# The value products of the first attention stage in 512 columns for four heads at once

### What is the reference?

```python
def _cross_attention(q_in, kv_in, wq, bq, wk, bk, wv, bv, wo, bo, bias_k, bias_v):
    qh = (q_in @ wq + bq).reshape(b, q_len, H, K)
    kh = (kv_in @ wk + bk).reshape(b, t, H, K)
    vh = (kv_in @ wv + bv).reshape(b, t, H, K)
    kh = jnp.concatenate([kh, jnp.broadcast_to(bias_k, (b, 1, H, K))], axis=1)
    vh = jnp.concatenate([vh, jnp.broadcast_to(bias_v, (b, 1, H, K))], axis=1)
    logits = jnp.einsum('bqhk,bthk->bhqt', qh, kh) / scale
    weights = jax.nn.softmax(logits, axis=-1)
    ctx = jnp.einsum('bhqt,bthk->bqhk', weights, vh).reshape(b, q_len, H * K)
    return ctx @ wo + bo

h = _layer_norm(x, ln1_scale, ln1_offset)
x = x + _cross_attention(h, xf_1, ...)        # xf_1 and xf_2 are the context
h = _layer_norm(x, ln2_scale, ln2_offset)
x = x + _cross_attention(h, xf_2, ...)
h = _layer_norm(x, ln_mlp_scale, ln_mlp_offset)
x = x + gelu(h @ w_fc1 + b_fc1) @ w_fc2 + b_fc2
```

### What does the change do?

The value weights of two pairs of heads are brought together: one product has 512 columns (four heads) in place of 256 (two heads), and fills one whole PSUM bank for each of the four tiles of 128 tokens. The products run only in the steps of even pairs, for that pair and the next one; steps of odd pairs have none. The four banks are the two of the keys and the two of the scores. The values of the later pair wait in the part of the arena where the raw context was (`late_values`). A pack now holds query, key and output weights and one half (128 rows) of the four heads' value weights; the other half lies in the pack in front and stays in `W[1]`, split by `split_half`. The first loads have five pieces, one of them that half (`raw_ahead`), in the order key, value half, other value half, query, output. The bias rows are loaded for two pairs at once. VectorE adds the bias in eight operations of 256 columns in an even step, in place of two of 512 columns in each step. For the second and third norm the normalized tiles are made a step later, behind `dve_heads`, in place of at the end of the step.

```diff
-        FIRST = (1, 2, 0, 3)
+
+
+        FIRST = (1, 3, None, 0, 2)
...
-        vraw = arena[:, ARENA - 4 * D:ARENA - 2 * D]
-        vdiff = [arena[:, ARENA - (2 - b) * D:ARENA - (1 - b) * D] for b in range(2)]
+        vraw = arena[:, ARENA - 6 * D:ARENA - 2 * D]
+        vdiff = arena[:, ARENA - 2 * D:ARENA]
+        v_high, v_half = semaphore("v_high"), semaphore("v_half")
...
-        def pair_bias(e, n):
-
-            e.wait_ge(s_vb, n * 16 + 16)
+        def pair_bias(e, m):
+
+            e.wait_ge(s_vb, m * 16 + 16)
+            wait(e, a_ve, m * 16)
+            src = vraw.rearrange("p (h b d) -> p h b d", h=2, b=2)
+            e.tensor_tensor(cut(vdiff, 2), src[:, :, 0, :], src[:, :, 1, :], ALU.subtract).then_inc(v_diff.sem, 1)
...
+        def split_half(e, n):
+
+            a = quarter(F_PIECES - 1)
+            e.wait_ge(s_raw, n * 16)
+            e.wait_ge(a_V, n // 2 * 16 + 16)
+            e.tensor_copy(W[1][0][:, a], raw[:, a]).then_inc(v_high, 1)
+            e.wait_ge(v_high, n // 2 + 1)
+            e.tensor_tensor(W[1][1][:, a], raw[:, a], W[1][0][:, a].bitcast(F32), ALU.subtract).then_inc(v_half, 1)
...
+        def first_place(i):
+
+            if FIRST[i] is None:
+                return raw_ahead, [w[:, quarter(F_PIECES - 1)] for w in W[1]]
+            return raw[:, quarter(FIRST[i])], [w[:, quarter(FIRST[i])] for w in W[0]]
...
             first(1)
+            first(2)
             e.dma_start(cols[:, :], cols_in[:, :]).then_inc(s_cols, 16)
             e.dma_start(vraw, vb_in[0, :].partition_broadcast(P)).then_inc(s_vb, 16)
-            first(2)
+            first(3)
             chunk_x(1)
             chunk_ctx(1)
-            first(3)
+            first(4)
...
+            def dve_tiles(self, e, c, l):
+                self.dve_half(e, c, l)
+                self.dve_x_b(e, c, l)
+
             def dve_x_a(self, e, c, l=0):
                 self.dve_newton(e, c, l)
+                self.dve_half(e, c, l)
+
+            def dve_half(self, e, c, l):
...
+        BV = (0, 1, *BS)
...
+            e.wait_ge(a_ve, values_done(t, TPC - 1))
             for h in range(2):
...
-        def pe_values(e, t, j):
-            c, w = t % NCH, W[t // NCH % 2]
-            for i in range(2):
-                a = (c * TPC + 2 * j + i) * P
-                for k in range(KT):
-                    ins = split3(e, ps[:, j, i * D:(i + 1) * D], [x[:, k, a:a + P] for x in cT],
-                                 [x[:, (4 + k) * D:(5 + k) * D] for x in w], i == 0 and k == 0, k == KT - 1)
+        def values_done(t, i):
+
+            pair, c = t // NCH, t % NCH
+            return pair // 2 * 16 + (16 if pair % 2 else c * TPC + i + 1)
+
+        def late_values(c, n):
+
+            return ctxraw[:, n // 2, c * CH + n % 2 * D:c * CH + (n % 2 + 1) * D]
+
+        def pe_values(e, t, i):
+
+            a = (t % NCH * TPC + i) * P
+            for nth, k in enumerate((1, 0)):
+                if t == 0 and i == 0:
+                    pack_ready(e, t, 1 + nth)
+                ins = split3(e, ps[:, BV[i], :], [x[:, k, a:a + P] for x in cT],
+                             [x[:, 6 * D:8 * D] for x in W[1 - k]], nth == 0, nth == 1)
             ins.then_inc(a_V, 1)
...
         def pe_heads(e, t):
-            e.wait_ge(a_ve, two(t, 1))
+            e.wait_ge(a_ve, values_done(t, TPC - 1))
             e.wait_ge(a_pt, two(t, 1))
             wait(e, a_ol, two(t - 1, 1))
             for h in range(2):
                 for n in range(TPC):
+                    values = late_values(t % NCH, n) if t // NCH % 2 else vs[t % 2][:, n, :]
                     at = (h * TPC + n) * SEQ
                     for d in range(2):
                         for b in range(2):
                             keys, dims = slice(b * SEQ, (b + 1) * SEQ), slice(d * SEQ, (d + 1) * SEQ)
                             ins = e.matmul(ps[dims, BO + b, at:at + SEQ],
-                                           vs[t % 2][keys, n, h * DH0 + d * SEQ:h * DH0 + (d + 1) * SEQ],
+                                           values[keys, h * DH0 + d * SEQ:h * DH0 + (d + 1) * SEQ],
                                            pts[h][keys, n, :], start=True, stop=True)
...
-                for j in range(2):
-                    if u == 0:
-                        pack_ready(e, u, 1)
-                    e.wait_ge(a_ke, two(u, j))
-                    pe_values(e, u, j)
-                    if t >= 0 and j == 0:
-                        pe_transpose(e, t)
+                if u // NCH % 2:
+                    pe_transpose(e, t)
+                else:
+                    if u % NCH == 0:
+                        wait(e, v_half, u // NCH // 2)
+                    for i in range(TPC):
+                        if i < 2:
+                            e.wait_ge(a_ke, two(u, i))
+                        else:
+                            wait(e, a_sub, two(t, i - 2))
+                            n = norm_turn(t, 1, 2) if u else (0, 0)
+                            if n is not None and (n[0] or not u):
+                                e.wait_ge(norm0.s["ev"].sem, norm0.s["ev"].at((n[0] * NCH + n[1]) * KT + KT - 1))
+                        pe_values(e, u, i)
+                        if t >= 0 and i == 1:
+                            pe_transpose(e, t)
...
+        def dve_values(e, u):
+
+            e.wait_ge(v_diff.sem, v_diff.at(u // NCH // 2))
+            wait(e, a_O, two(u - 2, 1))
+            for i in range(TPC):
+                e.wait_ge(a_V, values_done(u, i))
+                e.tensor_tensor(vs[u % 2][:, i, :], ps[:, BV[i], 0:D], vdiff[:, 0:D], ALU.add)
+                e.tensor_tensor(late_values(u % NCH, i), ps[:, BV[i], D:2 * D], vdiff[:, D:2 * D], ALU.add).then_inc(a_ve, 1)
...
+                    ahead = norm_turn(t - 1, 2, 3)
+                    if ahead is not None and ahead[0]:
+                        norm0.dve_tiles(e, ahead[1], ahead[0])
...
-                e.wait_ge(v_diff.sem, v_diff.at(u // NCH))
-                for j in range(2):
-                    e.wait_ge(a_V, two(u, j))
-                    wait(e, a_O, two(u - 2, 1))
-                    e.tensor_tensor(vs[u % 2][:, 2 * j:2 * j + 2, :], cut(ps[:, j, :], 2),
-                                    each(vdiff[u // NCH % 2], 2), ALU.add).then_inc(a_ve, 1)
+                if u // NCH % 2 == 0:
+                    dve_values(e, u)
...
-                    norm0.dve_x(e, turn[1], turn[0])
+                    if turn[0]:
+                        norm0.dve_newton(e, turn[1], turn[0])
+                    else:
+                        norm0.dve_x(e, turn[1], turn[0])
...
+            both = slice(w // 2 * 4 * DH0, (w // 2 + 1) * 4 * DH0)
             packs.append([rows_on_partitions(g["wq"][:, c]), rows_on_partitions(g["wk"][:, c]),
-                          rows_on_partitions(g["wv"][:, c]), rows_on_partitions(g["wo"][c, :]), *bias])
+                          rows_on_partitions(g["wo"][c, :]), g["wv"][P:, both], *bias])
+            values.append(g["wv"][:P, both])
...
+    for n in range(1, 2 * NHP, 2):
+        packs[n][3] = values[n + 1] if n + 1 < 2 * NHP else nothing
+    packs.append([nothing] * 3 + [values[0], zero8])
```

More of the change, by code:

```diff
@@ L157, in build @@
         s_ctx = [semaphore(f"s_ctx{c}") for c in range(NCH)]
-        s_first = [semaphore(f"s_first{k}") for k in range(4)]
+        s_first = [semaphore(f"s_first{k}") for k in range(5)]
         def wait(e, sem, n):
@@ L204, in pack_read, with pair_columns @@
                 e.wait_ge(a_wo, two(n * NCH + NCH - 1, 1))
-        def pair_bias(e, n):
-            e.wait_ge(s_vb, n * 16 + 16)
+        def pair_bias(e, m):
[3 more added lines that the diff above has]
+            e.tensor_tensor(cut(vdiff, 2), src[:, :, 0, :], src[:, :, 1, :], ALU.subtract).then_inc(v_diff.sem, 1)
+        def pair_columns(e, n):
+            if n % 2 == 0:
+                pair_bias(e, n // 2)
+            e.wait_ge(s_raw, n * 16)
             pack_read(e, n - 2)
[L210 to L215, removed]
             e.tensor_copy(hbias[n % 2], raw[:, PACK:PCOLS]).then_inc(hb_ok, 1)
         def split_pool(e, n, nth):
-            b = n % 2
+            b, some = n % 2, F_PIECES - n % 2
             if n < NPAIR:
@@ L223, in split_pool @@
             pack_read(e, n - 2)
-            e.tensor_copy(W[b][0], raw[:, 0:PACK]).then_inc(p_hi.sem, 1)
+            wide = slice(0, some * PACK // F_PIECES)
+            e.tensor_copy(W[b][0][:, wide], raw[:, wide]).then_inc(p_hi.sem, 1)
             e.wait_ge(p_hi.sem, p_hi.at(nth))
-            for k in range(F_PIECES):
+            for k in range(some):
                 a = quarter(k)
@@ L229, in split_pool @@
             ins.then_inc(w_lo.sem, 1)
+        def split_half(e, n):
+            a = quarter(F_PIECES - 1)
+            e.wait_ge(s_raw, n * 16)
+            e.wait_ge(a_V, n // 2 * 16 + 16)
+            e.tensor_copy(W[1][0][:, a], raw[:, a]).then_inc(v_high, 1)
+            e.wait_ge(v_high, n // 2 + 1)
```

(98 more changed lines are left out.)

### Where does the old version spend its time?

How to read it: one execution, slowest core, us unless ns; L and a number is a source line. 1 busy time by engine, 2 the same in 40 slices (tenths; PEclk the granted TensorE clock), 3 DMA queues, 4 the chain that set the end, 5 groups by cost and what they waited for, 6 DMA issues and landing times. The chain is left out here.

```text
span 1559.0 us, 42832 instructions
## 1 busy us (share of the span) xinstructions
PE 1525.5 (98%) x18032; PEld 1345.6 (86%) x18032; DVE 966.2 (62%) x1986; ACT 856.8 (55%) x1611; POOL 404.6 (26%) x423
## 2 busy tenths in 40 slices
PE   8999999999999999999999999999999999999996
PEld 7998899889988898899889988978878888888864
DVE  7755545555577555555554676479996558865366
ACT  5544444444456444444444466577777567765476
POOL 1211011011124101101101223036764206542052
PEclk9999999999999999999999999999999999999998
DMA  5111011011011011001100000020002000000001
GB/s 207 36 35 35 2 36 35 2 35 36 2 36 36 2 35 36 8 29 36 36 2 28 29 2 28 1 83 3 3 29 83 1 28 3 30 3 28 8 21 55
DMA packets 18701, 46.03 MB, mean 30 GB/s; under 512 B 1456, under 2 KB 11712, under 8 KB 15568
## 3 DMA queue, kind: packets, MB, share of 16 engines
q1 hardware_dynamic: 14320, 39.07, 7.4%
q10 hardware_dynamic: 4192, 4.24, 0.8%
HBM read 39.11 MB, written 4.19 MB: 28 GB/s over the span
## 5 line engine op out<-in xcount | busy, mean ns | idle before, releaser
L175 PE MATMUL ps<-ch,W 128*128 128x512 f32 (+1 forms) x2484 | 594.3, 385 | 2.1 <-DVE ch L529 0.8
L175 PEld LDWEIGHTS ps<-ch,W 128*128 128x128 f32 x2484 | 430.7, 188 | 86.1 <-issue 2.8
L175 PEld LDWEIGHTS ps<-W,split_arena 128*128 128x128 f32 x3084 | 392.5, 188 | 26.2 <-issue 5.0
L175 PE MATMUL ps<-W,split_arena 128*128 128x256 f32 x3084 | 406.4, 283 | 3.7 <-DVE split_arena L1139 2.8
L175 PE MATMUL ps<-W,ch 128*128 128x256 f32 x1632 | 223.8, 287 | 0.3
L175 PEld LDWEIGHTS ps<-W,ch 128*128 128x128 f32 x1632 | 203.9, 191 | 1.2 <-ACT arena L1626 0.9
L821 ACT ACTIVATE arena<-ps 64x256 f32<-64x256 f32 x256 | 96.9, 379 | 192.8 <-PE ps L730 189.7
L921 DVE TENSOR_REDUCE small<-ps 128x4 f32<-128x260 f32 x128 | 54.1, 423 | 209.2 <-PE ps L669 209.2
L210 POOL TENSOR_TENSOR arena<-arena 128x256 f32<-128x256 f32 x16 | 11.8, 738 | 586.6 <-PE ps L175 586.0
L881 ACT ACTIVATE arena<-ps,hbias 128x512 f32<-128x512 f32 x128 | 88.0, 688 | 122.4 <-PE ps L175 121.7
L1009 DVE TENSOR_TENSOR arena<-ps,arena 128x512 f32<-128x512 f32 x128 | 87.9, 691 | 107.0 <-PE ps L175 106.8
(11 more groups left out here) (161 smaller groups left out, 1905.3 us busy)
## 6 DMA issues: line engine op xcount, KB each, us to landing
raw<-wpack SPq DMA_DIRECT2D x23, 1028.0 KB, 5.0
arena<-vb_in SPq DMA_DIRECT2D x16, 256.0 KB, 5.2
x_sb<-x_in SPq DMA_DIRECT2D x4, 512.0 KB, 8.2
arena<-ctxT SPq DMA_DIRECT2D x4, 512.0 KB, 9.1
spill<-x_sb ACTq DMA_DIRECT2D x1, 2048.0 KB, 10.5
arena<-spill ACTq DMA_DIRECT2D x1, 2048.0 KB, 9.5
arena<-ctx_tok SPq DMA_DIRECT2D x16, 128.0 KB, 2.1
out<-x_sb SPq DMA_DIRECT2D x7, 256.0 KB, 2.5
```

Of the source, the lines that this page charges most:

```text
L175: last = e.matmul(dst, lhs[a], rhs[b], start=start and n == 0, stop=stop and n == 2, skip_group_check=True)
```

### How fast was the old version?

| | before |
|---|---|
| time, median of 3 runs | 1560.45 us (1559.89 to 1560.63) |
| profiled execution: its time, its span | 1560.53 us, 1559.0 us |
| TensorE matmuls (PE) | 1525.5 us busy, 98% of the span |
| TensorE weight loads (PEld), overlapping PE | 1345.6 us, 86% |
| VectorE (DVE) | 966.2 us, 62% |
| ScalarE (ACT) | 856.8 us, 55% |
| GpSimd (POOL) | 404.6 us, 26% |
| granted TensorE clock, mean | 0.996 of full speed |

### What did the forecast say?

The prediction took TensorE to bound the first stage, priced by the time between matmul starts. From 1560.5 us it took 10 us for wider value products and added 3 us for start and norms: about 1553 us, range 1545 to 1560.

### Faster or slower?

The kernel needs nearly the same time, 0.47% less.

The changed kernel takes 1552.89 us (median, 1552.56 to 1553.26), the kernel before 1560.28 us: 7.4 us less, a ratio of 0.9953 with a 95% interval of 0.9943 to 0.9964. It is faster, by 0.5%. The profiled executions took 1560.53 and 1552.62 us.

The account below looks back on a forecast made before the run.

Parts of the forecast that it names:

- The bound: First stage: TensorE sets the pace, never waiting from 200 to 400 us; the time from one matmul to the next counts.
- The gain: Value products, first stage: 24 matmuls of 256 columns become 12 of 512 per step, 0.16 us less, 10 us over 64 steps.
- The start: First loads: one more quarter pack, a doubled bias row and two pieces split before the first values, 2 us lost.
- The norms: Softmax normalization chain: the moved norm tiles delay it in a few steps, 1 us lost in all.
- The net: Whole kernel: 1560.5 - 10 + 3, about 1553 us; 0.75 for faster.
- The other side: 32 steps without values: softmax chain later than TensorE, 0.5 us wait each, 16 us, 1569 us; slower had 0.11.

### Why the prediction came out right, and which terms were off

**The main cause.** The kernel became 7.4 us faster (1560.28 to 1552.89) because the value products cost less per column at 512 columns than at 256. With nothing but these products cut to 256 columns again, the changed kernel took 1560.34 us, the time of before. The reason is the weight load that each matmul brings: cut to 128 columns a matmul still took 0.111 us, which is read as the pace of the loads of 128 columns; a matmul of 256 columns, at 0.119 us, hardly covers such a load, and one of 512 columns, at 0.228 us, covers it twice. With loads of half as many columns the kernel with 256 columns fell from 1560.34 to 1551.51 us, while the one with 512 columns stayed where it was (1553.27 against 1552.89). With half a load the 256 columns took 0.114 us, half of what 512 took; why a load of 0.111 us still costs 0.005 us under them is not shown.

The Trainium skill, in "TensorE: Matmul & The Clock Gate", section "LDWEIGHTS (loading the stationary operand)", gives a load's time as its columns divided by 1.2, in ns, whatever the rows: an estimate from that page is 107 ns for 128 columns. The trace agrees with that within 4%: the floor here was 111 ns.

**The bound.** The prediction took TensorE as the pace and the time from one matmul to the next as the price, not busy time over count. That was right. Busy time over count would have given 19 us; the starts gave 10; the runs show 7.4. The Trainium skill's "Perfetto Trace Analysis", section "Identifying the Most-Contended Engine", says that matmul busy time is a poor measure of the distance to the limit. The trace agrees: PE is busy 98% of the span before and after.

**The gain was mis-sized.** The prediction's 0.16 us a step, 10 us over 64 steps, measured 0.12 us a step (28.20 - 27.96 over two steps), or 0.93 us in a set of 8 steps and 7.4 us in the stage. It was a small difference of two large numbers, read from one burst each: 0.227 us for a matmul of 512 columns and 0.120 for one of 256 against 0.228 and 0.119 measured, and an error of 0.001 us in each, 24 and 12 times a step, makes 2.3 us of the 2.6.

**The start was mis-sized, with the wrong sign.** The prediction took off 2 us, for more bytes and more splitting ahead of the first values. The bytes and the splits came (transfers at 0.71 of their share in the first 30 us in place of 0.64), but the first set of 8 steps gained 1.64 us beyond its share of the steady gain. In TensorE's list of waits the first 60 us of the kernel before have these beside the wait before the first matmul, where TensorE ran ahead of VectorE and, in the last, of ScalarE (line, releaser, us in total, times, longest):

```profile
...
PE ps L730 <- DVE arena L934: 0.9, 1, 0.9
PE ps L175 <- DVE ch L529: 0.8, 2, 0.5
PE ps L554 <- DVE split_arena L914: 0.7, 1, 0.7
PE ps L669 <- ACT arena L881: 0.3, 1, 0.3
```

In the changed kernel (after) the first two are gone, the third is shorter, and the scores wait longer: first for the copy of the queries out of PSUM, then for what the list calls "issue" (by the code and the end of VectorE's work it is the copies of the values):

```profile
...
PE ps L720 <- ACT arena L952: 0.8, 1, 0.8
PE ps L720 <- issue: 0.7, 1, 0.7
PE ps L602 <- DVE split_arena L984: 0.3, 1, 0.3
PE ps L602 <- DMA cols<-cols_in: 0.2, 1, 0.2
```

The first four steps now hold the value products of eight, so TensorE has 2.6 us more to do in each while VectorE is late with the first normalizations. That this work covers the waits is read from the trace; no run isolated it, and as listed the waits differ by 0.7 us, less than the 1.64. The list is short of the whole, since it counts from the modelled end of a group of matmuls, and where nothing waits the next group starts about 0.2 us ahead of that end (in after, transposes at 303.14 us end at 303.74 by the model, and the next group starts at 303.49). VectorE's sum of the probabilities, which runs once a step, shows in the first two steps when the time was won. Before, then after:

```profile
24.70 0.69 DVE L928 TENSOR_REDUCE small<-arena 128x8 f32<-128x520 f32 x1 [0.69 <-ACT arena L859]
...
38.96 0.69 DVE L928 TENSOR_REDUCE small<-arena 128x8 f32<-128x520 f32 x1 [0.49 <-ACT arena L859]
```

```profile
26.91 0.69 DVE L998 TENSOR_REDUCE small<-arena 128x8 f32<-128x520 f32 x1 [0.77 <-ACT arena L930]
...
42.53 0.69 DVE L998 TENSOR_REDUCE small<-arena 128x8 f32<-128x520 f32 x1 [0.49 <-ACT arena L930]
```

The changed kernel is 2.21 us later at the first and 3.57 at the second, but has by then done value products worth 2.61 and 5.22 us more: 0.4 us won by the first sum, and all of the 1.6 by the second. With the products cut to 256 columns the start gained 1.2 us as well, so most of it is not the columns.

**The norms were mis-sized.** 1 us was taken off for the moved norm tiles; the steps around the second and third norm lost 2.1 us against their share. The move itself was not the loss: with the tiles put back at the end of the step the kernel took 1554.77 us, 1.9 us more. Nor were the columns: with the products cut to 256 columns the same steps lost 2.1 us too. What is left is the order with its short steps, in which VectorE's extra work for the norm has less room. Around the second norm, from 420 to 520 us, the kernel before has no wait of TensorE; after has one of 0.15 us at the transposes of a step without values, and this one at the output product right behind that step:

```profile
459.10 3.14 PE L175 MATMUL ps<-W,split_arena 128*128 128x256 f32 x24 [0.39 <-DVE split_arena L984]
```

That the short steps are the cause is read from these waits; no run took them away alone.

**The net was right partly by luck.** A gain of 10 - 3 = 7 us was forecast; 7.4 + 1.6 - 2.1 = 6.9 was found in the stage, and three terms that were each off by 1 to 4 us cancelled.

**The other side did not come.** By the prediction, a wait of 0.5 us for the softmax in each of the 32 steps without values would have made it 1569 us. In the trace the probabilities are ready 0.7 us ahead of the transposes in such a step, as forecast, and only two steps of the stage show a wait there, 0.3 us in sum:

```profile
PE ps L791 <- DVE arena L1004: 0.3, 2, 0.2
```

### What carries over to other kernels?

Price a change of matmul shape by the time between starts, over a whole step: take an instruction that runs once a step as a ruler, and do not subtract two bursts. A matmul whose columns take barely longer than its weight load (here 256 columns against a load of 128) pays for the load, and widening it pays until the load has room; making it narrower than that saves next to nothing on each matmul. When work is gathered into some of the steps, look at the short ones: what other engines do there once in a while (here a norm) may no longer fit under TensorE.

### What did the runs show of the hardware?

A matmul of 128 columns with a new load of 128 took 0.111 us and one of 256 columns 0.119 us: halving the columns below 256 saved 7%, and cutting the products to 128 columns cost 166 us in this kernel (1718.72 against 1552.89). With 64 columns in the load the 256 columns took 0.114 us, half of the 0.228 us of 512 columns, at a granted clock of 0.996 in both runs.
